# A transformer layer on one core: links of VectorE's chains as steps of their own, and every matmul at the size of the array

**Trace summary.** The page is one execution under the profiler, slowest core; times in us unless marked ns, Lnnn a source line. Parts: engine busy times, 40 slices in busy tenths (PEclk is TensorE's granted clock), DMA queues, the critical chain, the costliest instruction groups (busy, mean ns, idle before and its releaser), DMA issues.

```text
span 155.4 us, 4895 instructions
## 1 busy us (share of the span) xinstructions
PE 134.9 (87%) x1704; PEld 89.7 (58%) x1704; DVE 138.1 (89%) x335; ACT 123.5 (79%) x244; POOL 92.2 (59%) x204
## 2 busy tenths in 40 slices
PE   6878999999999999999999999899999898973310
PEld 6252755747676876656576786575786565551100
DVE  3569889998999999999999999999999997988893
ACT  3364789999798999997999999899998999970000
POOL 1079937238537933888196889280797646670922
PEclk9999999999999999999999999999999999997555
DMA  4998000000000000100000100001011221200113
GB/s 150 324 400 317 15 11 6 19 17 11 19 19 4 0 4 15 27 19 5 4 19 4 23 18 1 4 2 21 4 23 20 85 74 68 71 2 0 68 68 135
DMA packets 10233, 8.15 MB, mean 52 GB/s; under 512 B 6113, under 2 KB 9442, under 8 KB 10082
## 3 DMA queue, kind: packets, MB, share of 16 engines
q1 hardware_dynamic: 9922, 7.41, 14.9%
q10 hardware_dynamic: 288, 0.43, 0.9%
HBM read 4.56 MB, written 2.10 MB: 43 GB/s over the span
## 4 chain that ended last, share of the span: by engine, by line
PE 54%; DVE 32%; issue 4%; ACT 4%; POOL 3%; POOLq 0%; DVEq 0%; ACTq 0%
DVE nmax L647 15%; PE front_ps L831 14%; PE score_ps L774 9%; PE mix_ps L792 5%; PE score_ps L771 5%; PE side_ps L800 3%; PE side_ps L812 3%; DVE fo L719 3%; ACT prob L528 2%; DVE amax L683 2%; DVE stat L601 2%; PE side_ps L803 2%; PE dense_ps L870 2%; PE mix_ps L751 2%; PE dense_ps L855 2%
## 5 line engine op out<-in xcount | busy, mean ns | idle before, releaser
L528 ACT ACTIVATE prob<-score_ps 128x512 bf16<-128x512 f32 x160 | 89.8, 606 | 6.8 <-PE score_ps L774 2.9
L647 DVE TENSOR_REDUCE nmax<-front_ps 128x1 f32<-128x320 f32 (+21 forms) x137 | 88.1, 678 | 5.4 <-PE front_ps L832 3.7
L831 PE MATMUL front_ps<-qkA 128*128 128x384 bf16 (+9 forms) x176 | 52.0, 330 | 2.3 <-DVE nmax L647 1.9
L774 PE MATMUL score_ps<-qkA 128*128 128x512 bf16 x96 | 35.3, 381 | 0.9 <-ACT prob L528 0.5
L792 PEld LDWEIGHTS mix_ps<-qkv,prob 128*128 128x128 bf16 x640 | 27.2, 96 | 8.9 <-issue 1.0
L792 PE MATMUL mix_ps<-qkv,prob 128*128 128x17 bf16 x640 | 31.7, 171 | 0.5 <-DVE att L663 0.4
L832 PE MATMUL front_ps<-tab 128*128 128x32 bf16 (+2 forms) x176 | 31.9, 184 | 0.0
L771 PE MATMUL score_ps<-qkA,kD 128*128 128x128 bf16 x256 | 24.2, 219 | 1.4 <-ACT prob L528 1.2
L831 PEld LDWEIGHTS front_ps<-qkA 128*128 128x128 bf16 x176 | 17.0, 96 | 11.7 <-issue 5.3
L832 PEld LDWEIGHTS front_ps<-tab 128*128 128x128 bf16 x176 | 17.0, 97 | 2.6
L538 ACT ACTIVATE qkA<-side_ps 128x1024 bf16<-128x1024 bf16 x16 | 16.7, 1041 | 2.3 <-PE side_ps L812 2.2
(11 more groups left out here) (73 smaller groups left out, 191.6 us busy)
## 6 DMA issues: line engine op xcount, KB each, us to landing
out<-fo SPq DMA_DIRECT2D x7, 256.0 KB, 2.2
kD<-in_own SPq DMA_DIRECT2D x3, 512.0 KB, 6.7
xres<-in_x SPq DMA_DIRECT2D x1, 1024.0 KB, 8.5
kD<-qkA SPq DMA_DIRECT2D x64, 16.0 KB, 1.9
xt<-in_xT SPq DMA_DIRECT2D x1, 768.0 KB, 6.0
qkA<-peakT SPq DMA_DIRECT2D x32, 4.0 KB
xt<-in_xT SPq DMA_DIRECT2D x2, 128.0 KB, 3.4
out<-fo SPq DMA_DIRECT2D x2, 128.0 KB, 2.1
```

Source lines behind the costliest of these rows:

```text
L528: act.activation(prob[:, u % PROB_RING, :].rearrange("p (h t c) -> p t h c", h=GH, c=SUB), score_ps[u % SCORE_RING][:, :].rearrange("p (t ...
L647: dve.tensor_reduce(to, src, AX.X, ALU.max, negate=True).then_inc(max_ok, 1)
L774: mm = pe.matmul(score_ps[u % SCORE_RING][:, :].rearrange("p (t c) -> p t c", c=TOK), qkA[:, n, GH + g, TOK * j:TOK * (j + 1)], qkA[:, n, ...
L831: pe.matmul(bank, queries, qkA[:, n, GH + g:GH + g + fit, 0:wide], start=True, stop=False)
```

**Timings so far.**

| what | us |
|---|---|
| median of the runs (2) | 158.97 |
| lowest, highest | 158.03, 159.92 |
| profiled execution, own time | 157.2 |
| its span, first to last instruction | 155.4 |

**Reference program.**

```python
# x: (4, 512, 256) bf16; 16 query heads, 4 key/value heads, head width 16
q = x @ Wq + bq; k = x @ Wk + bk; v = x @ Wv + bv
q = q * cos + rotate_half(q) * sin;  k = k * cos + rotate_half(k) * sin
attn = einsum('bikgd,bjkd->bkgij', q by group, k) * 16 ** -0.5     # 4 query heads share one k, v
p = softmax(where(causal, attn, min), axis=-1)
x = layernorm(x + (p @ v) @ Wo)                                    # eps 1e-5, over the 256 features
in_scale = max(max|x|, 1e-7) / 127 per token;  q8 = clip(round(x / in_scale), -128, 127)
h = float16(int(q8 @ weight.T) * in_scale * w_scale + bias)
out = layernorm(x + h)
```

**Change tried.** On VectorE, four links become steps of their own. `statistics` keeps the statistics alone; the aggregates are step e (after s) and J (after Z). B keeps the maximum alone; b is the scale and j its reciprocal. N keeps the reciprocal, A is the multiplication behind it. The clear of `fence` is dropped, and so is the clear of `ones`.

On TensorE, the bias matmul reads `heat` (128 rows of ones) and a `bqkv` of 128 rows, all but the first of which GpSimd clears ahead of its DMA; SyncE waits for this before it issues that DMA. The transpose of the maxima reads a `peak` of 128 columns (halves), of which `nmax` is the first 32; GpSimd clears the others once. f still copies 32 rows.

All five lists are in a new order. The diff shows VectorE's, GpSimd's and SyncE's whole and the end of TensorE's; ScalarE's is moved by a few places all along.

```diff
@@ -90,55 +90,55 @@
...
-        S146 L5 S147 S148 S149 U7 W144 W145 S150 W146 W147 S151 W148 M7 S152 W149 W150 S153 W151 S154 W152 S155 S156 W153 W154
-        S157 W155 D6 S158 S159 L6 W156 W157 W158 W159 U8 M8 D7 L7 D8 L8
...
+        S145 L5 S146 S147 W144 W145 U7 S148 S149 W146 M7 S150 W147 S151 W148 S152 W149 S153 S154 D6 S155 S156 L6 S157 S158
+        W150 W151 W152 S159 W153 W154 W155 W156 W157 W158 W159 U8 M8 D7 L7 D8 L8
...
     "vector": """
-        R0 R1 X0 X1 X2 X3 X4 X5 X6 X7 X8 X9 X10 X11 X12 X13 X14 X15 X16 X17 X18 X19 X20 X21 X22 X23 r0 X24 X25 X26 X27 X28 X29
-        X30 X31 X32 X33 X34 r1 X35 X36 X37 X38 X39 X40 X41 X42 X43 X44 X45 s0 X46 X47 X48 X49 X50 X51 X52 X53 r2 X54 X55 B0
-        X56 X57 X58 X59 X60 q0 X61 X62 d0 X63 r3 X64 l0 X65 X66 r4 X67 X68 X69 X70 X71 X72 X73 s1 X74 X75 X76 r5 X77 X78 X79
-        B1 X80 X81 X82 q1 X83 X84 d1 X85 Z0 X86 l1 X87 X88 s2 X89 X90 r6 X91 X92 X93 B2 X94 X95 q2 X96 X97 d2 X98 r7 X99 l2
-        X100 X101 X102 s3 X103 X104 X105 X106 X107 X108 r8 X109 B3 X110 X111 r9 X112 X113 Z1 X114 X115 s4 X116 Z2 X117 X118 q3
-        X119 X120 X121 B4 d3 X122 r10 X123 q4 X124 X125 l3 X126 X127 X128 d4 r11 X129 l4 X130 X131 r12 X132 s5 X133 X134 X135
-        N13 X136 Z3 B5 s6 Z4 q5 a6 d5 N14 l5 B6 q6 s7 Z5 a7 B7 d6 q7 l6 N15 H6 s8 Z6 a8 B8 d7 q8 l7 H7 d8 Z7 l8 H8 Z8 Y6 Y7 Y8
+        R0 R1 X0 X1 X2 X3 X4 X5 X6 X7 X8 X9 X10 X11 X12 X13 X14 X15 X16 X17 X18 X19 X20 X21 X22 X23 X24 X25 X26 r0 X27 X28 X29
+        X30 X31 X32 r1 X33 X34 X35 X36 X37 X38 X39 X40 X41 X42 X43 X44 X45 s0 X46 e0 X47 X48 X49 X50 X51 B0 X52 X53 b0 X54 r2
+        j0 X55 X56 X57 q0 X58 X59 X60 X61 d0 X62 X63 X64 r3 l0 X65 X66 X67 X68 s1 X69 e1 X70 X71 X72 X73 X74 X75 X76 r4 X77 r5
+        B1 X78 b1 j1 X79 q1 X80 X81 d1 X82 Z0 l1 X83 X84 s2 e2 X85 X86 X87 X88 X89 B2 r6 b2 X90 j2 X91 X92 X93 q2 J0 X94 X95
+        d2 X96 r7 X97 X98 l2 X99 X100 X101 Z1 r8 X102 X103 X104 s3 X105 e3 X106 X107 r9 X108 X109 X110 X111 B3 X112 s4 X113 e4
+        X114 b3 X115 j3 X116 X117 X118 q3 X119 X120 B4 d3 b4 X121 X122 j4 X123 l3 q4 X124 r10 d4 X125 l4 X126 X127 X128 r11
+        X129 X130 r12 X131 X132 s5 e5 J1 X133 X134 N13 A13 X135 X136 B5 b5 s6 j5 e6 Z2 a6 q5 B6 J2 d5 b6 N14 A14 l5 Z3 Z4 s7
+        j6 e7 q6 a7 B7 d6 J3 b7 l6 H6 N15 A15 Z5 Z6 s8 J4 e8 j7 J5 q7 a8 B8 d7 b8 j8 l7 q8 H7 d8 Z7 J6 J7 l8 H8 Z8 J8 Y6 Y7 Y8
     """,
     "gpsimd": """
-        R2 R3 K0 R4 K1 R5 R6 K2 R7 K3 N0 N1 K4 R8 R9 K5 m0 N2 R10 Q0 K6 R11 w0 N3 K7 R12 N4 K8 m1 R13 N5 K9 Q1 H0 H1 m2 z0 K10
-        Q2 R14 N6 N7 Y0 R15 m3 K11 H2 N8 N9 K12 z1 Q3 m4 K13 Q4 z2 K14 Y1 N10 H3 N11 H4 Y2 m5 N12 K15 Q5 m6 z3 Y3 H5 m7 z4 z5
-        m8 Y4 z6 Y5 z7 z8
+        R2 R3 K0 R4 K1 R5 R6 K2 R7 K3 N0 N1 K4 R8 R9 K5 m0 R10 Q0 N2 w0 R11 K6 N3 H0 K7 m1 K8 R12 N4 N5 K9 Q1 R13 m2 H1 N6 K10
+        Q2 R14 R15 N7 H2 m3 K11 N8 N9 z0 K12 Y0 m4 K13 Q3 Q4 H3 N10 K14 N11 H4 N12 m5 z1 K15 m6 Q5 Y1 z2 m7 Y2 H5 z3 Y3 m8 z4
+        z5 Y4 Y5 z6 z7 z8
     """,
     "sync": """
-        k0 g0 k1 g1 g2 k2 k3 g3 g4 k4 k5 g5 g6 k6 k7 g7 k8 g8 g9 k9 k10 g10 k11 g11 g12 k12 g13 k13 k14 g14 O0 k15 O1 g15 O2
+        k0 g0 k1 g1 k2 g2 g3 g4 k3 k4 g5 k5 k6 g6 g7 k7 g8 k8 k9 g9 k10 g10 k11 k12 g11 O0 k13 g12 g13 g14 k14 k15 g15 O1 O2
         O3 O4 O5 O6 O7 O8
     """,
 }
@@ -217,8 +217,7 @@
         wqkv = sb("wqkv", [128, KC, PC], bf16)
-        bqkv = sb("bqkv", [1, PC], bf16)
-        ones = sb("ones", [1, 128], bf16)
+        bqkv = sb("bqkv", [128, PC], bf16)
         heat = sb("heat", [128, TOK], bf16)
@@ -239,7 +238,8 @@
         kD = sb("kD", [128, OWN_RING, GROUPS, SUBS, TOK], bf16) if FOLD else None
-        nmax = sb("nmax", [128, ALL, GROUPS, SUBS], fp32)
+        peak = sb("peak", [128, ALL, TOK // 2], fp32)
+        nmax = peak[:, :, 0:GROUPS * SUBS].rearrange("p u (g t) -> p u g t", t=SUBS)
         peakT = sb("peakT", [GROUPS * SUBS * 2, ALL, 128], bf16)
@@ -257,7 +257,6 @@
         shift2 = sb("shift2", [128, ALL], fp32)
-        fence = sb("fence", [128, 1], fp32)
         x1 = sb("x1", [128, ALL, HID], bf16)
@@ -288,8 +287,8 @@
         xt_in = [sem(f"xt_in{n}") for n in range(3)]
-        roped_set, qkv_set, small_set, ones_set, wf_set = sems(
-            "roped_set", "qkv_set", "small_set", "ones_set", "wf_set")
+        roped_set, qkv_set, small_set, ones_set, wf_set, bias_zero, peak_zero = sems(
+            "roped_set", "qkv_set", "small_set", "ones_set", "wf_set", "bias_zero", "peak_zero")
         cos_ok, sin_ok, cosv_ok, sinv_ok = sems("cos_ok", "sin_ok", "cosv_ok", "sinv_ok")
@@ -361,7 +360,8 @@
             sp.dma_start(xt[:, :, 0:2 * TOK], xT[:, :, 0:2 * TOK]).then_inc(xt_in[0], 16)
-            sp.dma_start(bqkv[:, :], bqkv_in).then_inc(bias_in, 16)
+            sp.wait_ge(bias_zero, 1)
+            sp.dma_start(bqkv[0:1, :], bqkv_in).then_inc(bias_in, 16)
             sp.dma_start(xt[:, :, 2 * TOK:SEQ], xT[:, :, 2 * TOK:SEQ]).then_inc(xt_in[1], 16)
@@ -413,7 +413,9 @@
         def _(pool):
+            pool.memset(bqkv[:, :], 0.0).then_inc(bias_zero, 1)
             pool.memset(qkv[:, :, :, VAT + DH:], 1.0).then_inc(qkv_set, 1)
+            pool.memset(peak[:, :, GROUPS * SUBS:], 0.0).then_inc(peak_zero, 1)
             pool.memset(mhalf[:, :], -0.5).then_inc(small_set, 1)
@@ -518,8 +520,8 @@
             act.dma_start(tab[:, :], table).then_inc(table_in, 16)
-            act.wait_ge(ones_set, 2)
-            act.activation(started[:, :], ones[:, 0:1], ACT.Exp)
+            act.wait_ge(ones_set, 1)
+            act.activation(started[:, :], heat[0:1, 0:1], ACT.Exp)
 
@@ -580,7 +582,6 @@
             dve.memset(heat[:, :], 1.0).then_inc(ones_set, 1)
-            dve.memset(ones[:, :], 1.0).then_inc(ones_set, 1)
             for slot in range(2):
@@ -595,12 +596,14 @@
 
-            def statistics(p, stat, mom, src, stats, ready):
+            def statistics(p, stat, src, stats):
                 ms, part, done = tiles_of(p)
...
                     dve.bn_stats(stat[:, m, :], src[m - ms[0]]).then_inc(stats, 1)
+
+            def gathered(p, stat, mom, stats, ready):
+                ms, part, done = tiles_of(p)
                 dve.wait_ge(stats, done)
-                dve.memset(fence[:, :], 0.0)
                 for m in ms:
@@ -659,13 +662,16 @@
                     dve.reciprocal(rden[:, u % SUMS_RING, :], mixed[:, :, DH]).then_inc(den_ok, 1)
+                elif kind == "A":
                     dve.wait_ge(den_ok, u + 1)
...
                     dve.wait_ge(dense_full, dense_at("M", u) + 1)
-                    statistics(u, stat, mom, [dense_ps[:, m * HID:(m + 1) * HID] for m in range(len(ms))], stat_ok, mom_ok)
+                    statistics(u, stat, [dense_ps[:, m * HID:(m + 1) * HID] for m in range(len(ms))], stat_ok)
+                elif kind == "e":
+                    gathered(u, stat, mom, stat_ok, mom_ok)
                 elif kind == "a":
@@ -682,15 +688,15 @@
                                       apply_absolute_value=True).then_inc(amax_ok, len(ms))
-                    if u in FAST or not POOL_SCALE:
-                        before = slow_tiles if POOL_SCALE else 0
-                        dve.wait_ge(amax_ok, done)
-                        dve.tensor_scalar(qsc[:, part], amax[:, part], Q_EPS, 1.0 / 127.0, ALU.max, ALU.mult)\
-                            .then_inc(qsc_ok, len(ms))
-                        dve.wait_ge(qsc_ok, done - before)
-                        if LINEAR_ACT and u not in FAST:
-                            dve.tensor_copy(qscf[:, part], qsc[:, part])
-                        dve.reciprocal(qrec[:, part], qsc[:, part]).then_inc(qrec_ok, len(ms))
+                elif kind == "b":
+                    ms, part, done = tiles_of(u)
+                    dve.wait_ge(amax_ok, done)
+                    dve.tensor_scalar(qsc[:, part], amax[:, part], Q_EPS, 1.0 / 127.0, ALU.max, ALU.mult)\
+                        .then_inc(qsc_ok, len(ms))
+                elif kind == "j":
+                    ms, part, done = tiles_of(u)
+                    dve.wait_ge(qsc_ok, done)
+                    dve.reciprocal(qrec[:, part], qsc[:, part]).then_inc(qrec_ok, len(ms))
                 elif kind == "q":
@@ -736,7 +742,9 @@
                         dve.wait_ge(h2_ok, done)
-                    statistics(u, stat2, mom2, [h2[:, m, :] for m in ms], stat2_ok, mom2_ok)
+                    statistics(u, stat2, [h2[:, m, :] for m in ms], stat2_ok)
+                elif kind == "J":
+                    gathered(u, stat2, mom2, stat2_ok, mom2_ok)
                 elif kind == "Y":
@@ -746,7 +754,7 @@
         def _(pe):
-            pe.wait_ge(ones_set, 2)
+            pe.wait_ge(ones_set, 1)
             for _ in range(WARM):
@@ -800,7 +808,7 @@
                         pe.wait_ge(bias_in, 16)
-                    pe.matmul(bank[:, 0:PC], ones[:, :], bqkv[:, :], start=False, stop=True).then_inc(filled, 1)
+                    pe.matmul(bank[:, 0:PC], heat[:, :], bqkv[:, :], start=False, stop=True).then_inc(filled, 1)
```

(30 more changed lines are left out.)

30 lines of the change are left out of this document (7 added, 23 removed).

**After the run.** The edit saved 3.5% of the run time.

The changed kernel takes 153.16 us in the median of 11 runs, the kernel before 159.73 in that of 10 runs beside it; the ratio is 0.965, with a 95% interval of 0.959 to 0.971. It is made from the fast executions of both kernels alone, so it is not the quotient of these two medians (0.959). The profiled executions took 153.37 and 157.2 us, 3.8 us apart.

The account below looks back on a forecast made before the run. Taken as bound: TensorE, VectorE and ScalarE within 4%, TensorE coming last. Half of ScalarE's waits 2.5, start 0.4, less 0.3 at D6: 2.6 us off the profiled 157.2 gives 154.6, times 1.011 156.3 us; range 153.2 to 159.6.

Parts of the forecast that it names:

- rival B: ScalarE's idle time, 6.0 us up to the last row-maximum, closes nearly wholly: 153.9 us; chance 0.22.
- the sum: Whole kernel: 2.5 from ScalarE's waits plus 0.4 at the start less 0.3 lost at D6, 2.6 us gained.
- the body: First exponential to last row-maximum on VectorE, 106.1 us; three engines within 4%, ScalarE idle 6.0 us.
- The narrow matmuls, 0.18 us each: TensorE's bias matmuls and peak transposes: each of 32 costs 0.18 us in size changes, 5.8 in all.
- The links, 0.19 and 0.13: VectorE's dependent neighbours: 0.19 us per scale or reciprocal link, 0.13 per statistics-to-aggregate link; nothing with other work between.
- I take half, 2.5: ScalarE's 4.9 us of waits for scores: half comes back, as relieving one engine uncovers the other two.
- The orders at nothing: Reordered lists of GpSimd and SyncE: moved steps were taken as covered and costed at nothing.
- The clears at 0.03: VectorE's 18 dropped clears: each worth between 0 and 0.06 us, taken as 0.03, 0.5 in all.
- The start, 0.4 earlier: Side-bank matmuls ahead of the first exponential: each shorter by 0.08 to 0.18, so it comes some 0.4 us earlier.
- The stall at D6, 1.0 us: TensorE's D6, moved ahead of an earlier score, waits for VectorE: ScalarE's stall 1.0 us, 0.3 more than before.
- GpSimd's cover: GpSimd's 3.79 us idle before m8 covers, by little, 3.5 us of work moved ahead of it.
- The final chain at 0: The last tile's chain behind the last normalisation: the same in both VectorE orders, gain 0.

Follow-up runs that it names:

- new_joined: Changed kernel with all four VectorE links joined again and the clears back, new order and full-size matmuls kept: 157.37 us, 0.996 of the kernel before.
- before_warm: Kernel before with more matmuls added at the start for TensorE's clock: 158.43 us, 1.001 of the kernel before.
- new_clears2: Changed kernel with the 18 one-column clears back, each ahead of its aggregates: 153.03 us, 0.966 of the kernel before.
- old_split: Kernel before, old order and narrow matmuls, with VectorE's links split one or two steps later, clears dropped: 163.27 us, 1.029 of the kernel before.

**Why the prediction was right, and where it missed.**

The direction and the two mechanisms were right, the size was not: 2.6 us forecast against 3.8 between the profiled executions and 5.6 by the ratio. What came has the size of rival B: it gave 153.9 us, and 158.97 x 0.965 is 153.4. It lies outside the forecast's own range (154.6 to 158.0, to which I gave 0.50) and inside the whole range, 153.2 to 159.6, only because that was stretched down to take in B. In the terms of the sum, between the profiled executions: the body gained 3.9 us (106.1 to 102.2) where I had 2.5, D6 and the rest up to the last normalisation gained 0.5 (16.2 to 15.7) where I had a loss of 0.3, and the start lost 0.5 where I had a gain of 0.4. So it was 4.4 for 2.2 in the stretch, and the missed start hides a part of this.

- **What bounds it.** Right in that three engines are within 4% and ScalarE waits for its suppliers; its idle time in the body fell to 2.6 us, where I had written 3.5. But from the table of waits I took TensorE for what comes last. The runs give VectorE's links 4.3 us and TensorE's sizes 2.6: TensorE, which ScalarE waits for, waits for VectorE in turn (2.4 us of waits at fronts in new_joined, 0.9 here).
- **The narrow matmuls, 0.18 us each.** Right as TensorE's own time (0.26 to 0.17 behind one, 0.16 to 0.05). Of 4.3 us, 2.6 reached the end in this order.
- **The links, 0.19 and 0.13.** Right, and shown at the end: 4.3 us for joining all, 3.8 by the count.
- **"I take half, 2.5".** This is the step that failed. I halved the relief of both suppliers on ScalarE's side. The runs show it whole for VectorE's links and 0.6 of it for TensorE's, in the new order; in the old order the sizes alone brought 1.8 of 4.3, near my half. The two parts' prices, 4.3 and 2.6, add up to more than the whole gain of 4.4, so if they add, the new order with neither is worse than the old. That version was not run; with all matmuls full the new order with joined links is 1.7 us worse than the old (122.2 against 120.5).
- **The orders at nothing.** Missed in both directions. I treated the saving of a link as independent of its place; in the old order the split makes the stretch 2.5 us longer, and the new order without it 1.7 us longer.
- **The clears at 0.03.** No price shows, and the upper bound of 0.06 fell. The three unsplit links without a clear show no price: the last one starts at 147.35, 0.03 after its statistics' end.
- **The start, 0.4 earlier.** Wrong: 0.5 later. The gain itself came: from P4 (13.83, above; 12.77 in before) to the first exponential it is 4.87 us instead of 5.41. But P4 starts 1.06 us later. Of this 0.63 is there at the first projection already (4.58, behind 0.80 of waiting for `xt`, instead of 3.95), and 0.43 comes between it and P4, where TensorE ran at the lower clock for 5 us longer in this execution. before_warm, at full speed from its first projection at 4.56 on, has its first exponential at 18.70 as well, so the clock is not all of it. Why `xt` was there later was not measured. The rows, two of before, then one of the changed kernel:

```profile
3.95 0.80 PE L800 MATMUL side_ps<-wqkv,xt 128*128 128x384 bf16 x2
...
12.77 0.50 PE L800 MATMUL side_ps<-wqkv,xt 128*128 128x384 bf16 x2
```

```profile
4.58 0.80 PE L808 MATMUL side_ps<-wqkv,xt 128*128 128x384 bf16 x2 [0.80 <-DMA xt<-in_xT]
```

- **The stall at D6, 1.0 us.** Wrong. TensorE reaches D6 at 132.21 and goes on, 0.22 behind a score that waited for ScalarE; VectorE's q6 had ended at 131.29, 0.9 us earlier, where in before TensorE waited 0.56 for VectorE at D6:

```profile
131.00 0.29 DVE L711 TENSOR_SCALAR q<-ratio 128x512 bf16<-128x512 bf16 x1
...
131.99 0.39 PE L782 MATMUL score_ps<-qkA 128*128 128x512 bf16 x1 [0.20 <-ACT prob L530]
132.21 0.39 PE L870 MATMUL dense_ps<-tab,q 128*128 128x128 bf16 x4
```

- **GpSimd's cover.** It held, with 1.50 us left before m8 of the earlier trace rows's 3.79; but H5, late, now holds VectorE's H6 for 0.37 us:

```profile
139.49 0.19 POOL L429 TENSOR_TENSOR vare<-mom,epsc 128x1 f32<-128x1 f32 x1 [1.50 <-DVE mom L608]
...
135.19 0.71 DVE L736 TENSOR_TENSOR f<-fo,bfc 128x512 f16<-128x512 f32 x1 [0.37 <-POOL h L509]
```

- **The final chain at 0.** Right: 14.9 us before and after.
- **The rules of the Trainium skill.** The drain at a change of tiling mode (TensorEngine Tiling (Array Packing), Key Properties) agrees with the gaps that came and went with the sizes. The Trainium skill's advice on chained operations (VectorE: DVE Perf Modes, Rules for kernel authors) is to bring down their count and not their semaphores, as a drain happens regardless. By it new_joined and new_clears2, with the same operations and the same waits on VectorE, would take the same time; the stretch of new_joined is 4.5 us longer (122.2 against 117.7), so here the measurement decides: it also counts what stands between the two ends of a link.

**What to carry to other kernels.**

Read the starts of dependent and of independent neighbours on an engine that is full: the difference is what a link costs, and with other work between it is free, but only in an order in which those who wait for the result stand later too. Where several engines are within a few per cent of each other, don't halve every relief alike: here one came through whole, the other by 0.4 to 0.6. The engine named at the waits needn't be the one whose relief counts most: ask what that engine waits for in turn. Keep all matmuls of a stream at one size when the narrow ones would stand alone among full ones.

**What the hardware showed that I had not expected.**

- A one-column clear of 59 ns ahead of the aggregates shows no price: with 18 of them in the kernel the stretch was 117.7 us, without them 117.9.
- How long the start runs slow differs from one profiled execution to the next: 384-column matmuls still took 0.53 us at 9.67 in the changed kernel and at 14.74 in old_split, whose first exponential came at 21.5 us instead of 18.2; in before they took 0.33 from 5.51 on. The column of granted clock shows 1.00 for the slow window 7.8 to 9.9 of the changed kernel as for the one of 10 to 12 behind it. That these are the two clock levels is my reading of the durations. The DMA traffic is no rival: its share is about 1 in both windows. The row of old_split, then the two windows of the changed kernel:

```profile
14.74 0.53 PE L839 MATMUL front_ps<-qkA 128*128 128x384 bf16 x1
```

```profile
7.80:9.90 2.10, 2.10 (x13) 1.31 (x11) 0.63 (x4) 1.11 (x2) 0.72 (x2) 1.00 1.02 378
10.00:12.00 2.00, 1.75 (x17) 0.95 (x16) 0.87 (x3) 1.71 (x3) 1.87 (x5) 1.00 1.03 399
```
